# The products behind the tensor pass: made with features as rows in a stage of their own, or with nodes as rows inside the next stage's normalised table

## The chip, the cores and the metric

The kernel runs on one core of a Trainium2 chip. The metric is the device time of one execution in microseconds (us). Three runs of the kernel before gave 4099.24, 4104.77 and 4106.22 us; the median is 4104.77 us.

## The reference

Four graph networks run one after the other over 6250 nodes of 128 features and 100000 edges, each followed by a residual sum and a layer norm over the features of a node. The change lies between the first and the second. Cut to what matters, with x a matrix of nodes by features:

```python
# end of the first network, behind its sum over edges (agg)
out = node_attr * (x @ W_sc) * c1 + node_attr * (agg @ W_l2) * c2
x = layernorm(x + out)                       # per node, over its 128 features
# begin of the second network
table = concat(x @ W_msg + b_msg, x @ W_att[:d] + b_att)   # 129 columns, gathered per edge later
```

node_attr is one number for each node. The sum over edges has two halves of 128 features each, so three products of 128 by 128 are added up: one of x and one of each half.

## The kernel before, in words

Six large regions of on-chip memory, X, A, B, C, D and E, hold 128 partitions by 6400 columns of float32. In X, A and B a column is a node and a partition a feature: X holds the features, A and B the two halves of the sum over edges. The 6250 nodes are padded to 6272, which are 49 blocks of 128.

The program is a row of stages. Each is a block with a list of instructions per engine, and the engines meet at its end. The order within an engine is written out by hand; semaphores join the engines. Around the change the stages are:

1. The tensor pass (the sum over edges), `tensor_pass`. At the end of SyncE's list it issues two large loads: `node_attributes` (lines 3029 and 1105) spreads the row of 6272 node attributes over all 128 partitions of C, 3136 KB, and `features` (lines 3030 and 1109) loads x into X, 3136 KB, once E and X have been stored as parts of the dense matrix and are free.
2. `features_end` (line 3090): VectorE clears the padding of X, then SyncE waits for both loads.
3. `tensor_post_phase` (lines 2453 to 2496, "tpost"): 14 chunks of 448 nodes. TensorE multiplies weight matrices (stationary, 128 by 128) with 448 columns of X, A and B (moving) into one PSUM tile, so a row of the result is a feature. VectorE multiplies that by the attributes in C (line 2489, into `scaled`) and adds it to X in place (line 2494). SyncE issues ten small loads (`gate_loads` and `slot_loads`) at its start.
4. A wait for `gate_loads`, and one small addition `gsum` (line 3115) in a block of its own.
5. `norm_product_phase` under the name "tab1" (lines 456 to 670): 7 groups of 7 blocks of nodes. TensorE transposes a group of X into `turned` (line 554), so a partition is a node. VectorE takes the mean and variance of each node (`statistics`, lines 597 and 601) and factors (`factors`, lines 607 and 609); ScalarE takes the root (line 522) and normalises into `rows` (line 531). TensorE transposes back (`turn_back`, line 563), ScalarE copies that into X (line 518, `restored`), and TensorE multiplies each block of X (stationary) with the 129 columns of the message weights (`multiply`, lines 575 and 577) into `product`, which has one buffer. VectorE adds the bias into `found` (`evacuate`, lines 625 and 628) and SyncE stores it in the table (line 665). GpSimd clears A and E meanwhile (line 512). TensorE's order is turn(i), turn_back(i-2), multiply(i-3); VectorE's is evacuate(i-4), statistics(i), factors(i); ScalarE's is normalise(i-1), root(i), restore(i-2).
6. The gated pass over edges, which gathers from the table. It starts when the last part of the table has landed.

A float32 product is two LDWEIGHTS and two MATMUL instructions in the trace; a float32 transpose is one of each.

Of the kernel before, what the change touches and what calls it, by code (L numbers as in the profile page):

```python
# [28 lines left out]
P = 128  # L29
# [426 lines left out]
def norm_product_phase(nc, name, X, table, ident, eps, rhs, bias, plus=None, parts=None, rest=None, clear=(),  # L456
                       loads=None, room_free=()):

# [3 lines left out]
    with Scope(nc, name) as s:  # L462
# [3 lines left out]
        found = s.sb("found", [P, 2, SUB, width]) if parts is None else rest  # L466
        stage = s.sb("stage", [P, 2, W]) if plus is not None else None
        turned, back, product = s.ps("turned", [P, 2, 1024]), s.ps("back", [P, 1024]), s.ps("product", [P, 1024])
        staged, flipped, counted, aggregated = (s.sem(n) for n in ("staged", "flipped", "counted", "aggregated"))
# [6 lines left out]
        @block.gpsimd  # L476
        def _(pool):
            def add(i):

                if i >= 2:  # L480
                    pool.wait_ge(flipped, i - 1)
                nc.gpsimd.tensor_tensor(stage[:, i % 2, :], X[:, i * W:(i + 1) * W], plus[:, i * W:(i + 1) * W],
                                        ALU.add).then_inc(staged, 1)

            def first_term(i):
                c = i % 2

                if i >= 2:
                    pool.wait_ge(stored[c], 16 * (i // 2))
                if i == 0:  # L490
                    for sem, value in room_free:
                        pool.wait_ge(sem, value)
                pool.wait_ge(evacuated, i + 1)
                nc.gpsimd.tensor_copy(parts[:, c, :, 0, :], found[:, c, :, :]).then_inc(first_made, 1)

            def second_term(i):
                pool.wait_ge(rest_made, i + 1)
                nc.gpsimd.tensor_copy(parts[:, i % 2, :, 1, :], found[:, i % 2, :, :]).then_inc(second_made, 1)

            pieces = [region[:, region.shape[-1] * i // count:region.shape[-1] * (i + 1) // count]  # L500
                      for i in range(count) for region in clear]
            if plus is not None:
                add(0)
            for i in range(count + 4):
                if plus is not None and i + 1 < count:
                    add(i + 1)
                if parts is not None and 0 <= i - 4 < count:
                    first_term(i - 4)
                    second_term(i - 4)
                if i < count:  # L510
                    for piece in pieces[i * len(clear):(i + 1) * len(clear)]:
                        nc.gpsimd.memset(piece, 0.0)

        @block.scalar
        def _(act):
# [8 lines left out]
            def normalise(i):  # L524
# [5 lines left out]
                for b in range(SUB):  # L530
                    ins = nc.scalar.activation(rows[:, c, b, :], turned[:, c, b * P:(b + 1) * P], ACT.Identity,
                                               bias=nm[:, c, b:b + 1], scale=rs[:, c, b:b + 1])
# [11 lines left out]
        def _(pe):  # L544
            def turn(i):
                c = i % 2

                if i >= 2:
                    pe.wait_ge(normed, i - 1)
                if plus is not None:  # L550
                    pe.wait_ge(staged, i + 1)
                for b in range(SUB):
                    nodes = X[:, i * W + b * P:i * W + (b + 1) * P] if plus is None else stage[:, c, b * P:(b + 1) * P]
                    ins = nc.tensor.transpose(turned[:, c, b * P:(b + 1) * P], nodes, ident[:])
                ins.then_inc(flipped, 1)
# [33 lines left out]
        def _(dve):  # L589
            def statistics(i):  # L590
# [3 lines left out]
                if i >= 2:  # L594
                    dve.wait_ge(normed, i - 1)
                for b in range(SUB):
                    ins = nc.vector.bn_stats(stats[:, c, b, :], turned[:, c, b * P:(b + 1) * P])
                ins.then_inc(counted, 1)
# [58 lines left out]
        def _(sp):  # L657
            if loads is not None:
                loads.issue(sp)
            for i in range(count):  # L660
                c = i % 2
# [1790 lines left out]

def tensor_post_phase(nc, X, aggs, lhs, attr_bc, loads):

    with Scope(nc, "tpost") as s:
        acc = s.ps("acc", [P, 2, 512])
        scaled = s.sb("scaled", [P, 2, CHUNK])
        summed, weighed, added = s.sem("summed"), s.sem("weighed"), s.sem("added")
        block = s.block()

        @block.sync
        def _(sp):
            for load in loads:
                load.issue(sp)

        @block.tensor
        def _(pe):
            def body(i):
                for c in range(2):
                    n = i * 2 + c  # L2470

                    if holds_back(n - 1):
                        pe.wait_ge(weighed, n - 1)
                    for k, region in enumerate([X] + aggs):
                        ins = nc.tensor.matmul(acc[:, c, 0:CHUNK], lhs[k], cols(region, n * CHUNK, CHUNK),
                                               start=(k == 0), stop=(k == len(aggs)))
                    ins.then_inc(summed, 1)
            looped(pe, CHUNKS // 2, body)

        @block.vector  # L2480
        def _(dve):
            def body(i):
                for c in range(2):
                    n = i * 2 + c
                    dve.wait_ge(summed, n + 1)

                    if holds_back(n - 1):
                        dve.wait_ge(added, n - 1)
                    nc.vector.tensor_tensor(scaled[:, c, :], acc[:, c, 0:CHUNK], cols(attr_bc, n * CHUNK, CHUNK),
                                            ALU.mult).then_inc(weighed, 1)  # L2490
                for c in range(2):
                    n = i * 2 + c
                    dve.wait_ge(weighed, n + 1)
                    nc.vector.tensor_tensor(cols(X, n * CHUNK, CHUNK), cols(X, n * CHUNK, CHUNK), scaled[:, c, :],
                                            ALU.add).then_inc(added, 1)
            looped(dve, CHUNKS // 2, body)


def gru_phase(nc, X, agg, H, hidden_r, hidden_n, w, stats, slot_sums, slot_idx, inv_count, ident, room):
# [468 lines left out]
def gnn_kernel(nc, inp, out):  # L2968
# [3 lines left out]
    with sbuf:  # L2972
# [41 lines left out]
        with ExitStack() as st:  # L3014
            def w(name, shape):
                return st.enter_context(nc.sbuf_tensor(name, shape, F32))
            wsc, wa, wb = w("wsc", [P, P]), w("wa", [P, P]), w("wb", [P, P])
            early = st.enter_context(ExitStack())

            def early_w(name, shape, dt=F32):  # L3020
                return early.enter_context(nc.sbuf_tensor(name, shape, dt))
            wl1, fc1, fc2 = early_w("wl1", [P, P]), early_w("fc1", [BASIS, HID]), early_w("fc2", [HID, P])
            attr_col = early_w("attr_col", [P, BLOCKS])
            edge_attr = D[:, 0:TILES * 4]
# [3 lines left out]
            attributes = Loads(nc, "attributes", [(edge_attr, inp["edge_attr"])])  # L3028
            node_attributes = Loads(nc, "node_attributes", [(C[:, 0:NP], inp["attr_row"].broadcast_to([P, NP]))])
            features = Loads(nc, "features", [(X[:, 0:NP], inp["x_T"])])  # L3030
# [47 lines left out]
                                pieces=pieces, rows=first_rows,  # L3078
                                behind_stage=E[:, REGION - GROUP_TILES * MUL:], attributes=node_attributes, features=features, room=D[:, TILES * 4:TILES * 4 + 2 * GROUP_TILES * P],
                                build=(0, (0, len(NEAR_RUNS)), build_key, build_low, offsets, build_same, build_iota,  # L3080
# [4 lines left out]
            with Scope(nc, "features_end") as s:  # L3085
# [3 lines left out]
                def _(dve):  # L3089
                    nc.vector.memset(X[:, NP:REGION], 0.0)  # L3090
            node_attributes.await_all()
            features.await_all()

            with ExitStack() as st:
# [12 lines left out]
                slot_loads = Loads(nc, "slot", [(src, inp["src"]), (dst, inp["dst"]), (before, inp["dst_before"])])  # L3107
                tensor_post_phase(nc, X, [A, B], [wsc[:], wa[:], wb[:]], C, [gate_loads, slot_loads])
                gate_loads.await_all()
                with Scope(nc, "gsum") as s:  # L3110
# [3 lines left out]
                    def _(dve):  # L3114
                        nc.vector.tensor_tensor(gsum[:], gb[:, 0:2], gb[:, 3:5], ALU.add)
                t1 = dram("table_gate", (NP, P + 1))
                norm_product_phase(nc, "tab1", X, t1, ident, eps, wmsg[:], bmsg, clear=[A[:], E[:]])
                msg.close()
# [112 lines left out]
def host_layout(inputs):  # L3231
# [61 lines left out]
    attr[:N_NODES] = g["node_vec1"][:, 0]  # L3293
    o["attr_row"], o["attr_col"] = attr[None, :], attr.reshape(BLOCKS, P).T

# [61 lines left out]
```

## Time and profile before

| what | value |
|---|---|
| median of three runs | 4104.77 us |
| profiled execution, its own time | 4103.71 us |
| its span, first to last instruction | 4101.8 us |
| mean granted TensorE clock | 0.867 of full |
| TensorE matmul / weight load busy | 78% / 56% of the span |
| VectorE / GpSimd / ScalarE busy | 57% / 66% / 30% |
| stage 3 (tpost), 1149.05 to 1184.80 us | 35.75 us |
| stage 5 (tab1) to its last evacuation, 1185.9 to 1230.3 us | 44.4 us |

The shares are means over stages with different limits. The change touches about 2% of the span, so the stretch from 1133 to 1236 us is read by itself, in order of time. In a row of the timeline the bracket at the end says how long the engine was idle before the instruction, and what released it.

### The profile page before, as it was taken

How to read it: one execution, taken by the hardware profiler on the slowest of the kernel's cores; microseconds unless marked ns; L12 is line 12 of the kernel's file. 1: busy time of each engine (PE TensorE's matmuls, PEld its weight loads, DVE VectorE, ACT ScalarE, POOL GpSimd, SP SyncE). 2: the span in 40 equal slices, each digit the busy share in tenths (PEclk: the TensorE clock that was granted, in tenths of full speed). 3: DMA queues.
4: the chain of work that ended last, by engine and by line, in shares of the span. 5: the costliest groups of instructions: out<-in, count | busy, mean ns of one | idle time of the engine just before them, and what ended most of it. 6: DMA issues, size and time to landing. Idle time of an engine off the chain costs nothing. (4 is left out here: it accounts for less than half of the span.)

```text
span 4101.8 us, 70326 instructions
## 1 busy us (share of the span) xinstructions
PE 3214.3 (78%) x23528; PEld 2287.9 (56%) x23529; DVE 2348.8 (57%) x7900; ACT 1234.0 (30%) x2830; POOL 2713.2 (66%) x2717
## 2 busy tenths in 40 slices
PE   3787788888777888845544458997999889997997
PEld 3666666766655565523322235555666666675554
DVE  5787788998746676666667672335233343334223
ACT  2333344445424554343322340003111121112112
POOL 3777777777617677457747746754777577775774
PEclk7899999999988999865555569998999999998998
DMA  4535455567835554213344549974999679996995
GB/s 150 111 81 107 100 113 111 119 128 139 148 123 136 130 141 122 60 51 82 81 94 83 112 99 301 291 221 143 305 304 299 217 263 305 306 301 207 297 291 184
DMA packets 527966, 702.81 MB, mean 171 GB/s; under 512 B 71097, under 2 KB 419400, under 8 KB 526836
## 3 DMA queue, kind: packets, MB, share of 16 engines
q1 hardware_dynamic: 419956, 436.30, 38.8%
q0 software_dynamic: 107648, 261.94, 22.8%
q8 instruction: 195, 3.19, 0.3%
q14 instruction: 167, 1.37, 0.1%
HBM read 579.27 MB, written 118.69 MB: 170 GB/s over the span
## 5 line engine op out<-in xcount | busy, mean ns | idle before, releaser
L1730 POOL DMA_INDIRECT pass_rows<-table_sage,src_idx x1040 | 998.5, 960 | 353.5 <-issue 298.6
L1120 POOL DMA_INDIRECT first_rows<-table_tensor,src_idx x768 | 764.5, 995 | 285.8 <-issue 227.1
L1779 PE MATMUL pass_dense_ps<-x 128*128 128x512 f16 x3528 | 603.6, 327 | 31.5 <-DMA x<-table_sage 29.7
L2824 POOL DMA_INDIRECT sort_rows<-table_sort,slot_idx x392 | 400.8, 1022 | 171.6 <-issue 157.4
L1779 PE MATMUL pass_dense_ps<-rb 128*128 128x512 f16 x2646 | 467.1, 332 | 29.8 <-DMA rb<-table_sage 25.5
L1779 PEld LDWEIGHTS pass_dense_ps<-x 128*128 128x128 bf16 x3528 | 335.5, 98 | 244.6 <-DMA x<-table_sage 31.6
L1374 POOL DMA_INDIRECT pass_rows<-table_gate,src_idx x314 | 330.6, 1053 | 165.7 <-issue 90.2
L1207 PE MATMUL pass_sums_ps<-pass_hot,pass_prod_a 128*128 128x128 f32 x1568 | 238.2, 299 | 172.4 <-DVE rb L1224 170.6
L1779 PEld LDWEIGHTS pass_dense_ps<-rb 128*128 128x128 bf16 x2646 | 229.1, 98 | 236.4 <-DMA rb<-table_sage 24.3
L1858 DVE TENSOR_TENSOR pass_scaled_sums<-pass_sums_ps,rc 128x52 f32<-128x52 f32 (+16 forms) x316 | 56.9, 222 | 516.1 <-PE pass_sums_ps L1821 471.6
L1207 PEld LDWEIGHTS pass_sums_ps<-pass_hot,pass_prod_a 128*128 128x128 f32 x1568 | 207.6, 205 | 224.2 <-DVE rb L1224 211.6
L1468 PE MATMUL pass_dense_ps<-pass_weighted,rd 128*128 128x512 f32 (+1 forms) x588 | 236.8, 550 | 71.2 <-DVE pass_weighted L1559 71.1
L1137 ACT ACTIVATE pass_hidden<-pass_hidden_ps 100x512 f32<-100x512 f32 x198 | 118.1, 597 | 564.6 <-PE pass_hidden_ps L1174 564.5
L1858 DVE TENSOR_TENSOR rb<-pass_sums_ps,rc 128x66 f32<-128x66 f32 (+10 forms) x104 | 24.2, 232 | 391.6 <-PE pass_sums_ps L1821 384.0
L2739 PE MATMUL sort_counts_ps<-sort_hot_key,sort_hot_low 128*128 128x512 bf16 x340 | 143.6, 561 | 116.9 <-DVE sort_hot_key L2718 86.7
L1207 PE MATMUL pass_sums_ps<-pass_hot,rd 128*128 128x128 f32 x1568 | 224.7, 290 | 0.0
L1184 PE MATMUL pass_weight_ps<-fc,pass_hidden 100*128 100x128 f32 x1576 | 217.7, 283 | 0.0
L1821 PE MATMUL pass_sums_ps<-pass_hot,pass_rows 128*128 128x62 bf16 (+15 forms) x5040 | 199.2, 193 | 22.1 <-issue 14.0
L1468 PEld LDWEIGHTS pass_dense_ps<-pass_weighted,rd 128*128 128x128 f32 x588 | 117.9, 211 | 168.0 <-issue 87.7
L1821 PEld LDWEIGHTS pass_sums_ps<-pass_hot,pass_rows 128*128 128x128 bf16 x5040 | 189.7, 97 | 36.6 <-issue 28.1
L1207 PEld LDWEIGHTS pass_sums_ps<-pass_hot,rd 128*128 128x128 f32 x1568 | 208.6, 207 | 0.0
L1184 PEld LDWEIGHTS pass_weight_ps<-fc,pass_hidden 100*128 100x128 f32 x1576 | 202.5, 199 | 10.8 <-issue 2.1
(387 smaller groups left out, 6379.0 us busy)
## 6 DMA issues: line engine op xcount, KB each, us to landing
rb<-dense SPq DMA_DIRECT2D x196, 288.0 KB, 3.5
x<-dense SPq DMA_DIRECT2D x294, 192.0 KB
x<-table_sage SPq DMA_DIRECT2D x294, 192.0 KB
dense<-re SPq DMA_DIRECT2D x10, 3136.0 KB, 23.4
rb<-dense SPq DMA_DIRECT2D x98, 309.5 KB, 3.6
pass_counts<-dense SPq DMA_DIRECT2D x147, 192.0 KB
rb<-table_sage SPq DMA_DIRECT2D x294, 96.0 KB, 4.2
dense<-x SPq DMA_DIRECT2D x6, 3136.0 KB
```

The lines of the kernel that those rows point to most:

```text
L1120: nc.gpsimd.indirect_dma_start(rows[:, h, t, :], None, table, bass.IndirectOffsetOnAxis(ap=idx[:, at:at + 1], axis=0)).then_inc(gathered[h ...
L1137: nc.scalar.activation(hidden[:, q % 2, :], hidden_ps[0:HID, :], ACT.Silu, scale=1.0 / math.sqrt(BASIS)).then_inc(hidden_made, 1)
L1184: ins = nc.tensor.matmul(weight_ps[:, r, t * P:(t + 1) * P], hidden[:, r, t * P:(t + 1) * P], extra["w_fc2"], start=True, stop=True)
L1207: ins = nc.tensor.matmul(sums[:, a * WIN:(a + 1) * WIN], prod[:, r, t, :], hot[:, r, t, :], start=(t == 0), stop=(t == GROUP_TILES - 1))
L1374: nc.gpsimd.indirect_dma_start(rows[:, h, t, :], None, table, bass.IndirectOffsetOnAxis(ap=idx[:, at:at + 1], axis=0)).then_inc(gathered[h ...
L1468: ins = nc.tensor.matmul(dense_ps[:, at:to], messages[:, k, 0:P], weighted[:, n % 2, at:to], start=(b == 0), stop=(b == BLOCKS - 1))
L1730: nc.gpsimd.indirect_dma_start(rows[:, h, t, :], None, table, bass.IndirectOffsetOnAxis(ap=idx[:, at:at + 1], axis=0)).then_inc(gathered[h ...
L1779: ins = nc.tensor.matmul(dense_ps[:, a * bank_cols + at:a * bank_cols + to], table_ring[:, k, from_table:from_table + P], counts_ring[:, k ...
L1821: ins = nc.tensor.matmul(sums[:, r, a * P:a * P + reach], rows[:, h, t, at:at + P], hot[:, r, t, 0:reach], start=(t == 0 and part == 0), s ...
L1858: ins = nc.vector.tensor_tensor(scaled_sums[:, a, 0:reach], sums[:, r, a * P:a * P + reach], cols(inv_count, start, reach), ALU.mult)
L2739: ins = self.nc.tensor.matmul(self.counts[:, at:at + wide], self.hot_low[:, (t // G) % 2, t % G, :], self.hot_key[r][:, at:at + wide], sta ...
L2824: nc.gpsimd.indirect_dma_start(rows[:, b, j, :], None, table, bass.IndirectOffsetOnAxis(ap=slot_idx[:, at:at + 1], axis=0)).then_inc(gathe ...
```

## The change

tensor_post_phase is gone, and so is its stage. The stage "tab1" takes its work over by a new argument `mixed`: in turn(i), TensorE no longer transposes seven blocks of X; for each block it makes three products, with the block of X, A or B (128 features by 128 nodes) as the stationary operand and the weight matrix (128 columns) as the moving one. The result is in `turned` with nodes as partitions. VectorE then makes, for each of the seven blocks, `kept` = `turned` times the attribute of the node (one number for each partition, `attr_col`) plus x with nodes as rows; the statistics and ScalarE's normalising read `kept` in on-chip memory instead of `turned` in PSUM. turn(i) waits for `mixed_made` of i-2 instead of `normed` of i-2. x with nodes as rows comes from the host as a further input of the same size as the old load and is loaded into C in place of the spread attributes. GpSimd clears a part of A and E only after the turns that read it. The ten small loads are issued at the start of tab1, and gsum stands behind tab1 instead of ahead of it. The arguments for the load are in the same place of SyncE's order as before.

```diff
@@ norm_product_phase, GpSimd
                 if i < count:
+                    if mixed is not None:
+                        pool.wait_ge(flipped, min(i + 2, count))
                     for piece in pieces[i * len(clear):(i + 1) * len(clear)]:
@@ ScalarE, normalise
                 for b in range(SUB):
-                    ins = nc.scalar.activation(rows[:, c, b, :], turned[:, c, b * P:(b + 1) * P], ACT.Identity,
+                    nodes = turned[:, c, b * P:(b + 1) * P] if mixed is None else kept[:, c, b, :]
+                    ins = nc.scalar.activation(rows[:, c, b, :], nodes, ACT.Identity,
@@ TensorE, turn
-                if i >= 2:
+                if i >= 2 and mixed is None:
                     pe.wait_ge(normed, i - 1)
+                if i >= 2 and mixed is not None:
+                    pe.wait_ge(mixed_made, i - 1)
...
-                for b in range(SUB):
+                for b in range(SUB if mixed is not None else 0):
+                    for k, (region, weights) in enumerate(mixed["terms"]):
+                        ins = nc.tensor.matmul(turned[:, c, b * P:(b + 1) * P], region[:, i * W + b * P:i * W + (b + 1) * P], weights,
+                                               start=(k == 0), stop=(k == len(mixed["terms"]) - 1))
+                for b in range(SUB if mixed is None else 0):
@@ VectorE, statistics
+                if mixed is not None:
+                    for b in range(SUB):
+                        n = i * SUB + b
+                        ins = nc.vector.scalar_tensor_tensor(kept[:, c, b, :], turned[:, c, b * P:(b + 1) * P], mixed["scale"][:, n:n + 1],
+                                                             mixed["rows"][:, n, :], ALU.mult, ALU.add)
+                    ins.then_inc(mixed_made, 1)
+                    dve.wait_ge(mixed_made, i + 1)
                 for b in range(SUB):
-                    ins = nc.vector.bn_stats(stats[:, c, b, :], turned[:, c, b * P:(b + 1) * P])
+                    nodes = turned[:, c, b * P:(b + 1) * P] if mixed is None else kept[:, c, b, :]
+                    ins = nc.vector.bn_stats(stats[:, c, b, :], nodes)
@@ gnn_kernel
-            node_attributes = Loads(nc, "node_attributes", [(C[:, 0:NP], inp["attr_row"].broadcast_to([P, NP]))])
+            feature_rows = Loads(nc, "feature_rows", [(C[:, 0:NP], inp["x_rows"])])
...
-                tensor_post_phase(nc, X, [A, B], [wsc[:], wa[:], wb[:]], C, [gate_loads, slot_loads])
-                gate_loads.await_all()
+                t1 = dram("table_gate", (NP, P + 1))
+                norm_product_phase(nc, "tab1", X, t1, ident, eps, wmsg[:], bmsg, clear=[A[:], E[:]], loads=gate_loads, more_loads=[slot_loads],
+                                   mixed=dict(terms=[(X, wsc[:]), (A, wa[:]), (B, wb[:])], scale=attr_col,
+                                              rows=C[:, 0:NP].rearrange("p (b f) -> p b f", f=P)))
                 with Scope(nc, "gsum") as s:
...
-                norm_product_phase(nc, "tab1", X, t1, ident, eps, wmsg[:], bmsg, clear=[A[:], E[:]])
```

TensorE at the start of the stage behind the tensor pass. Before (L2475 is tpost, acc its PSUM tile; L554 the transposes of tab1, ident the identity):

```order
L2466 UNCONDITIONAL_BRANCH
L2475 MATMUL tpost_acc_ps<-x,wsc 128x448
L2475 MATMUL tpost_acc_ps<-ra,wa 128x448
L2475 MATMUL tpost_acc_ps<-rb,wb 128x448
...
L543 UNCONDITIONAL_BRANCH
L554 MATMUL tab_turned_ps<-ident,x 128x128 x21
L563 MATMUL tab_back_ps<-ident,tab_rows 128x128 x7
```

After (L560 are the products of turn(i), ra and rb are A and B):

```order
L547 UNCONDITIONAL_BRANCH
L560 MATMUL tab_turned_ps<-wsc,x 128x128
L560 MATMUL tab_turned_ps<-wa,ra 128x128
L560 MATMUL tab_turned_ps<-wb,rb 128x128
...
L573 MATMUL tab_back_ps<-ident,tab_rows 128x128 x7
```

The 42 products with 448 columns have moved into the place of the 49 transposes, as 147 products with 128 columns: 21 for each group.

VectorE at the same place. Before (L2489 and L2494 are tpost, of 448 columns; L597 the statistics):

```order
L2489 TENSOR_TENSOR tpost_scaled<-tpost_acc_ps,rc 128x448 x2
L2494 TENSOR_TENSOR x<-x,tpost_scaled 128x448 x2
...
L3115 TENSOR_TENSOR gsum<-gb 128x2
L238 UNCONDITIONAL_BRANCH
L588 UNCONDITIONAL_BRANCH
L597 BN_STATS tab_stats<-tab_turned_ps 128x6 x7
L601 BN_AGGR tab_mv<-tab_stats 128x2 x7
```

After (L609 is the new join, rc is C with x as rows; L615 the statistics):

```order
L598 UNCONDITIONAL_BRANCH
L609 SCALAR_TENSOR_TENSOR tab_kept<-tab_turned_ps,attr_col,rc 128x128 x7
L615 BN_STATS tab_stats<-tab_kept 128x6 x7
L619 BN_AGGR tab_mv<-tab_stats 128x2 x7
L625 RECIPROCAL tab_rs<-tab_sd 128x7
L627 SCALAR_TENSOR_TENSOR tab_nm<-tab_mv,tab_rs 128x7
```

VectorE's 28 operations on 448 columns are gone, seven on 128 columns stand ahead of each group's statistics, and gsum is no longer on the way into tab1.

## Rows read from the trace of the kernel before

**Rows 1.** The stretch by windows: busy time of each engine, clock, DMA share.
```profile
core 0: us, PE busy (x) PEld busy (x) DVE busy (x) ACT busy (x) POOL busy (x), PEclk, DMA share, GB/s
1149.05:1184.80 35.75, 33.88 (x84) 16.82 (x84) 16.21 (x28) 0.00 (x0) 0.00 (x0) 0.94 0.24 85
1185.90:1230.30 44.40, 36.04 (x294) 34.42 (x294) 24.80 (x126) 26.21 (x64) 11.29 (x14) 0.92 0.22 64
```
**Rows 2.** Timeline, start and end of tpost: start us, us, engine, line.
```profile
1149.09 1.83 PE L2475 MATMUL tpost_acc_ps<-x,wsc 128*128 128x448 f32 x2 [15.45 <-PEq L238]
...
1183.66 1.15 DVE L2494 TENSOR_TENSOR x<-x,tpost_scaled 128x448 f32 x2
1185.51 0.16 DVE L3115 TENSOR_TENSOR gsum<-gb 128x2 f32<-128x2 f32 x1 [0.70 <-PEq L238]
1185.93 0.86 POOL L512 MEMSET ra<- 128x914 f32 x1 [67.55 <-POOLq L238]
```
**Rows 3.** Timeline of weight loads in the tensor pass, clock near full.
```profile
1000.60 0.97 PEld L1207 LDWEIGHTS pass_sums_ps<-pass_hot,pass_prod_a 128*128 128x128 f32 x8
1001.49 0.97 PEld L1207 LDWEIGHTS pass_sums_ps<-pass_hot,rd 128*128 128x128 f32 x8
1002.38 0.75 PEld L1184 LDWEIGHTS pass_weight_ps<-fc,pass_hidden 100*128 100x128 f32 x6
```
**Rows 4.** Timeline of one cycle of tab1 on TensorE.
```profile
1206.05 0.96 PE L554 MATMUL tab_turned_ps<-ident,x 128*128 128x128 f32 x7
1206.85 0.93 PE L563 MATMUL tab_back_ps<-ident,tab_rows 128*128 128x128 f32 x7
1210.65 0.96 PE L554 MATMUL tab_turned_ps<-ident,x 128*128 128x128 f32 x7
```
**Rows 5.** Windows: clock at tpost's start, and in tab1.
```profile
1149.00:1153.50 4.50, 4.41 (x7) 2.20 (x8) 0.00 (x0) 0.00 (x0) 0.00 (x0) 0.53 0.45 127
1189.00:1193.00 4.00, 0.53 (x3) 0.53 (x4) 2.73 (x19) 3.04 (x9) 4.00 (x6) 0.73 0.00 0
1193.00:1197.00 4.00, 4.00 (x19) 3.64 (x18) 2.34 (x17) 3.16 (x9) 4.00 (x6) 0.50 0.01 4
1216.00:1230.00 14.00, 10.90 (x94) 10.27 (x91) 3.86 (x7) 3.30 (x7) 0.00 (x0) 1.00 0.35 100
```
**Rows 6.** Timeline behind the last turn of tab1, all engines.
```profile
1211.91 1.48 DVE L597 BATCH_NORM_STATS2 tab_stats<-tab_turned_ps 128x6 f32<-128x128 f32 x7
1213.42 0.58 DVE L601 BATCH_NORM_AGGREGATE tab_mv<-tab_stats 128x2 f32<-128x6 f32 x7
1214.03 0.30 ACT L522 ACTIVATE tab_sd<-tab_mv,eps 128x7 f32<-128x7 f32 x1 [1.06 <-DVE tab_mv L601]
1214.24 0.90 ACT L518 ACTIVATE x<-tab_back_ps 128x896 f32<-128x896 f32 x1
1215.26 0.96 PE L563 MATMUL tab_back_ps<-ident,tab_rows 128*128 128x128 f32 x7
1216.66 0.49 PE L575 MATMUL tab_product_ps<-wmsg,x 128*128 128x128 f32 x2 [0.44 <-DVE tab_found L628]
1230.09 0.16 DVE L628 TENSOR_TENSOR tab_found<-tab_product_ps,bmsg 128x7 f32<-128x7 f32 x1
1235.08 0.34 SPq L1360 DMA_DIRECT2D pass_counts<-dense  x1
```
**Rows 7.** Timeline of VectorE in a later pass, reading PSUM.
```profile
3861.08 0.35 DVE L1878 SCALAR_TENSOR_TENSOR ra<-pass_own_ps,sage_decoded_b,ra 128x128 f32<-128x128 f32 x1
3861.34 0.43 DVE L1846 TENSOR_TENSOR pass_hot<-sage_iota_half,rb 128x272 bf16<-128x272 f16 x1
```
**Rows 8.** DMA issues of 1105 to 1149 us: queue, size, us to landing.
```profile
rc<-in_attr_row SPq DMA_DIRECT2D x1, 3136.0 KB, 35.4
x<-in_x_T SPq DMA_DIRECT2D x1, 3136.0 KB, 15.0
```
**Rows 9.** Window with no TensorE work, ahead of tpost.
```profile
1134.00:1149.00 15.00, 0.00 (x0) 0.00 (x0) 0.23 (x2) 0.00 (x0) 0.00 (x0) 0.57 0.82 347
```
**Rows 10.** TensorE's waits of 1700 to 2100 us, one row: us, times, longest.
```profile
PE tab_blank_ps_ps L2628 <- PEq L238: 5.5, 1, 5.5
```

More of the change, by code:

```diff
@@ L456, in norm_product_phase @@
 def norm_product_phase(nc, name, X, table, ident, eps, rhs, bias, plus=None, parts=None, rest=None, clear=(),
-                       loads=None, room_free=()):
+                       mixed=None, more_loads=(), loads=None, room_free=()):
     SUB = 7
@@ L467, in norm_product_phase @@
         stage = s.sb("stage", [P, 2, W]) if plus is not None else None
+        kept, mixed_made = (s.sb("kept", [P, 2, SUB, P]), s.sem("mixed_made")) if mixed is not None else (None, None)
         turned, back, product = s.ps("turned", [P, 2, 1024]), s.ps("back", [P, 1024]), s.ps("product", [P, 1024])
@@ L659, in _ @@
                 loads.issue(sp)
+            for more in more_loads:
+                more.issue(sp)
             for i in range(count):
@@ L2450, in far_pass @@
     far.gathers[turn] += (WINDOWS - 1 + GROUPS) * T * 16
[L2453 to L2496, printed above, removed]
 def gru_phase(nc, X, agg, H, hidden_r, hidden_n, w, stats, slot_sums, slot_idx, inv_count, ident, room):
@@ L3017, in gnn_kernel @@
             wsc, wa, wb = w("wsc", [P, P]), w("wa", [P, P]), w("wb", [P, P])
+            attr_col = w("attr_col", [P, BLOCKS])
             early = st.enter_context(ExitStack())
@@ L3022, in gnn_kernel @@
             wl1, fc1, fc2 = early_w("wl1", [P, P]), early_w("fc1", [BASIS, HID]), early_w("fc2", [HID, P])
-            attr_col = early_w("attr_col", [P, BLOCKS])
             edge_attr = D[:, 0:TILES * 4]
@@ L3078, in gnn_kernel @@
                                 pieces=pieces, rows=first_rows,
-                                behind_stage=E[:, REGION - GROUP_TILES * MUL:], attributes=node_attributes, features=features, room=D[:, TILES * 4:TILES * 4 + 2 * GROUP_TILES * P],
+                                behind_stage=E[:, REGION - GROUP_TILES * MUL:], attributes=feature_rows, features=features, room=D[:, TILES * 4:TILES * 4 + 2 * GROUP_TILES * P],
                                 build=(0, (0, len(NEAR_RUNS)), build_key, build_low, offsets, build_same, build_iota,
@@ L3090, in _ @@
                     nc.vector.memset(X[:, NP:REGION], 0.0)
-            node_attributes.await_all()
+            feature_rows.await_all()
             features.await_all()
@@ L3115, in _ @@
                         nc.vector.tensor_tensor(gsum[:], gb[:, 0:2], gb[:, 3:5], ALU.add)
-                t1 = dram("table_gate", (NP, P + 1))
-                norm_product_phase(nc, "tab1", X, t1, ident, eps, wmsg[:], bmsg, clear=[A[:], E[:]])
                 msg.close()
@@ L3293, in host_layout @@
     attr[:N_NODES] = g["node_vec1"][:, 0]
-    o["attr_row"], o["attr_col"] = attr[None, :], attr.reshape(BLOCKS, P).T
+    o["attr_col"] = attr.reshape(BLOCKS, P).T
+    o["x_rows"] = x_T.T.reshape(BLOCKS, P, P).transpose(1, 0, 2).reshape(P, NP)
     l1, sc, l2a, l2b = (np.zeros((P, P), f32) for _ in range(4))
```

## The prediction

> **What bounds the kernel now.** The shares of the page are means over 4100 us, so I read the stretch around the change: first the windows of busy time, then the timeline in order of time, then the DMA issues. The windows show two stages one after the other [rows 1]. In tpost TensorE is busy 33.9 of 35.75 us and everything else waits for it. In tab1 it is busy 36.0 of 44.4 us. The timeline shows that nothing overlaps the two: tpost begins at 1149.09, VectorE's last addition there begins at 1183.66 and ends 1.15 us later, gsum comes at 1185.51, and tab1 begins at 1185.93 [rows 2]. The gated pass begins at 1235.08, 4.8 us after tab1's last evacuation at 1230.25 (start plus duration), because it needs the table's last store [rows 6]. So what counts is the time from 1149.06 to the last evacuation, 81.2 us, all of it on the path: later stages start when this one ends. Ahead of it TensorE is idle from 1134 to 1149 [rows 9], while the load of X lands [rows 8].
>
> **The change part by part.** I follow TensorE, since it is the engine with the most work in both stages.
>
> The pace of the new products. The trace has the same shape already: float32, 128 by 128 stationary, 128 columns moving, several added into one tile. Eight weight loads start at 1000.60, the next eight at 1001.49, the next group at 1002.38 [rows 3]. That is 0.89 us for 8, or 0.111 us for one pair of instructions, and a product is two pairs: 0.2225 us. A group of 7 blocks with 3 products is 21 × 0.2225 = 4.67 us. All 147 are 32.7 us. That is no less than the TensorE time they replace, so the gain does not come from fewer product cycles. It comes from dropping 49 transposes, from one stage start less, and from filling TensorE's holes in tab1.
>
> The cycle. In the middle of tab1 one cycle on TensorE (turn, turn_back, multiply) takes 1210.65 − 1206.05 = 4.60 us, of which the seven transposes are 1206.85 − 1206.05 = 0.80 [rows 4]. What is left, 3.80, stays (0.80 turn_back, 3.00 multiply). The new cycle is 3.80 + 4.67 = 8.47 us.
>
> Does another engine become slower than that? VectorE's new join reads PSUM, a number per partition and a second tensor; an operation of exactly that kind starts 0.26 us before the next one [rows 7]. Seven are 6 × 0.26 + 0.35 = 1.9 us. With statistics 1.5 and aggregate 0.6 [rows 6], the evacuation and the small factors, about 1.8 together, VectorE needs some 6 us of each 8.47 cycle; before, its work in the two stages was 16.2 + 24.8 us [rows 1], now it is 24.8 + 7 × 1.9 = 38. ScalarE's work does not change (26.2 us over seven cycles, 3.7 each). TensorE is the bound and waits for neither in the middle: turn(i) needs the join of i−2, two cycles back, and restore(i−3), which stands behind root(i−1) on ScalarE, ends about 5.6 us after turn(i−1) while TensorE needs it after 8.47. The added wait of GpSimd holds back only its clearing, 11.3 us of work that ends some 4 us behind the last turn, under the tail.
>
> The start. tpost's first 4.4 us ran at the half level, 1.2 GHz (0.53 granted over 4.5 us), after an idle stretch, and then at full [rows 5, 9]. The new stage begins after the same idle stretch with the same kind of work, so I give it the same 4.4 us: 20 pairs at 0.222, and the other 22 pairs of turn(0) at 0.111 = 2.45. turn(0) ends at 1149.06 + 6.9 = 1155.9. turn(1) and turn(2) follow at 4.67 each: 1165.3. turn(3) has turn_back(0) ahead of it (0.80): 1170.7. turn(4), turn(5) and turn(6) are three full cycles of 8.47: 1196.1. turn_back(0) needs normalise(0) at 1165.3; join, statistics, aggregate and root take 4.4 us from 1155.9 on, and ScalarE's whole work for a cycle is 3.7, so that is ready about a microsecond before, and I see no hole. Before, such a hole stood in tab1: the stretch 1189 to 1193 had 0.5 us of TensorE work, and the 4 us behind it ran at 0.50 [rows 5]. Since turn(i) no longer waits for ScalarE's normalising, this goes.
>
> The tail. Before, from the end of turn(6) (1210.65 + 0.80 = 1211.45 [rows 4]) to the start of multiply(4) it took 5.2 us, and from there to the last evacuation 13.6 [rows 6]. The first part grows: behind turn(6) stand now 0.15 to hand over, 1.9 of join, 0.1, 1.5 statistics, 0.6 aggregate, 0.4 root, 0.95 restore(4), 0.15, then 0.8 of turn_back(5); VectorE's evacuate(3), behind factors(6), ends at about the same moment. Sum 6.6 us. The second part does not change. The last evacuation ends at 1196.1 + 6.6 + 13.6 = 1216.3, against 1230.25: 13.9 us earlier. gsum now lies between tab1 and the gated pass; from gsum to the next stage's first instruction was 0.42 us [rows 2], which I put on the path. The gain is 13.5 us.
>
> The loads. The load of C moves the same 3136 KB, but out of 3136 KB of memory instead of one row of 25 KB read 128 times. Both lots of data share the queue's last 15 us, at 347 GB/s [rows 8, 9], which is 5.2 MB: 3.2 of X and 2.0 of C. If C had been through by then, X would land in 3.2 / 0.347 = 9.3 us, 5.7 earlier. If nothing of C had been through, 1.2 MB more would stand there, 3.6 us later. The trace does not show the new load; the nearest row is that of X, with the very layout of the new one, and the sizes are equal: I take zero and keep −5.7 and +3.6. The ten small loads were issued at the start of tpost and are issued at the start of tab1, the same moment; multiply(0) needs them some 20 us later.
>
> The profiled execution took 4103.71, so it should become 4090.2; it stands 1.1 below the median of 4104.77, which becomes **4091.3 us**.
>
> **The rivals.** (a) Weight loads are not hidden, and the kernel is slower. A product with 448 columns has a long matmul to hide its weight load; one with 128 has a short one. If in turn(i) each weight load waited for the matmul ahead of it, a pair would cost twice its 0.111, and the 294 pairs 32.7 us more: 4124. The point of decision is 13.5 / 294 = 0.046, a pair at 0.157 us. Against it stand the rows of the tensor pass, where pairs of just this shape go at 0.111 [rows 3]. The Trainium skill (TensorE: Matmul & The Clock Gate, section Part 3: Packing small matmuls — row/col tiling) speaks for this rival: it says that a weight load overlaps with matmuls in flight only when the two are in different row groups, and these products all use the full array. By that rule the time would be the 4124 above; the trace does not bear it out in the tensor pass.
>
> (b) The work moves and most of the gain is eaten, so that the time stays within 0.2%: the new straight list of TensorE is fetched while the ten small loads fill the queues, or the clock falls in the tail. For the first, a stage that starts with such a hole cost up to 5.5 us once [rows 10]. For the second, TensorE now waits 1.9 us behind multiply(3), where before it waited 0.44 [rows 6] and the clock stayed at 1.00 [rows 5]; at half level for some 4 us it would lose 2 to 4. Either with the load at +3.6 gives 4091.3 + 3 + 3.6 or so, 4096 to 4102. Against it: the tail held full clock in spite of three waits.
>
> (c) The load of C out of the way early: X lands 5.7 us sooner, 4085.6. For it, reading one row 128 times may be slow; against it, nothing in the rows says that the reading side is the limit.
>
> **How the numbers follow.** Forecast 70%, (b) 18%, (c) 6%, (a) 4%, and 2% for anything else. The forecast's own spread: 0.004 on the pair is 1.2 us, the start at half level for 2 us more or less is 1, the join 1, and the runs themselves spread over 7 us in three. The range 4084 to 4101 takes in (c), most of (b) and leaves (a) out. Faster by over 0.2% means below 4096.6, about what a measurement of this kernel can tell from no change: the forecast nearly whole, (c), and a part of (b), 80%. Within 0.2%: 15%. Slower: 5%.
>
> **What would show it.** In the profile after: no stage between the loads and tab1; turned's products in groups of 21 starting 8.5 us apart with 4.7 for each group; the clock at 1.00 from about 1153.5 on to the end of tab1; the join at 0.26 from start to start; the last evacuation near 1216 and the gated pass at 1221.5. The start of the stage at 1149 shows the loads' term. A group of 21 that takes over 6.6 us, or a hole of TensorE ahead of a turn, would make the prediction wrong.

## The result, and the profile after

| | before | changed |
|---|---|---|
| median of 22 runs, same chips | 4103.54 us | 4093.31 us |
| ratio, 95% interval | | 0.9979 (0.9973 to 0.9986) |
| profiled execution's span | 4101.8 us | 4096.1 us |
| start of the stage behind the loads | 1149.05 | 1146.08 |
| start of the gated pass | 1235.08 | 1227.97 |
| the stretch between | 86.03 us | 81.89 us |

The kernel is 10.2 us faster (interval 6 to 11 us). The forecast was 4091.3: 13.5 us below the median of three runs that was known then, 12.2 below the median of 22 here. But in the profiled execution only 86.03 − 81.89 = 4.1 us of it lie in the stretch that the change touches. The stage's start comes 3.0 us earlier, behind a pass that was not changed.

The timeline of the changed kernel on TensorE's weight loads and, in the second block, VectorE's first two joins (start us, us, engine, line; brackets are idle time ahead; rows left out are marked), to be read against [rows 2 to 4]:

```profile
1146.09 0.50 PEld L560 LDWEIGHTS tab_turned_ps<-wsc,x 128*128 128x128 f32 x2 [10.29 <-issue]
...
1176.53 0.80 PEld L573 LDWEIGHTS tab_back_ps<-ident,tab_rows 128*128 128x128 f32 x7
...
1185.11 0.80 PEld L573 LDWEIGHTS tab_back_ps<-ident,tab_rows 128*128 128x128 f32 x7
...
1189.01 0.30 PEld L560 LDWEIGHTS tab_turned_ps<-wsc,x 128*128 128x128 f32 x2
1189.23 0.30 PEld L560 LDWEIGHTS tab_turned_ps<-wa,ra 128*128 128x128 f32 x2
...
1193.69 0.80 PEld L573 LDWEIGHTS tab_back_ps<-ident,tab_rows 128*128 128x128 f32 x7
```

```profile
1153.43 1.90 DVE L609 SCALAR_TENSOR_TENSOR tab_kept<-tab_turned_ps,attr_col,rc 128x128 f32<-128x128 f32 x7 [14.45 <-PE tab_turned_ps L560]
...
1158.12 1.90 DVE L609 SCALAR_TENSOR_TENSOR tab_kept<-tab_turned_ps,attr_col,rc 128x128 f32<-128x128 f32 x7
```

A product takes 1189.23 − 1189.01 = 0.22 us, a group of 21 takes 1193.69 − 1189.01 = 4.68, a cycle 1185.11 − 1176.53 = 8.58 (forecast 0.2225, 4.67, 8.47). turn(6) ends at 1193.69, 47.6 us after the stage began; forecast were 47.0. Up to there the sum holds. What it missed comes behind that: the granted clock of TensorE falls from 1.00 to 0.50 (its two levels, 2.4 and 1.2 GHz). "Falls" means this from here on, and "holds" that it stays at 1.00. The tail of the changed kernel on the timeline, beside [rows 6]:

```profile
1194.01 1.90 DVE L609 SCALAR_TENSOR_TENSOR tab_kept<-tab_turned_ps,attr_col,rc 128x128 f32<-128x128 f32 x7 [2.73 <-PE tab_turned_ps L560]
1195.94 1.45 DVE L615 BATCH_NORM_STATS2 tab_stats<-tab_kept 128x6 f32<-128x128 f32 x7
...
1198.24 0.90 ACT L521 ACTIVATE x<-tab_back_ps 128x896 f32<-128x896 f32 x1
...
1199.19 1.75 PE L573 MATMUL tab_back_ps<-ident,tab_rows 128*128 128x128 f32 x7 [1.44 <-ACT x L521]
...
1222.54 0.16 DVE L646 TENSOR_TENSOR tab_found<-tab_product_ps,bmsg 128x7 f32<-128x7 f32 x1
```

The windows of the same stretch (busy time of each engine, clock in the third figure from the end), beside the last row of [rows 5]:

```profile
1193.00:1197.00 4.00, 4.00 (x38) 4.00 (x37) 2.96 (x13) 0.26 (x1) 2.97 (x4) 1.00 0.21 63
1197.00:1201.00 4.00, 2.56 (x17) 2.47 (x16) 2.42 (x14) 2.96 (x8) 0.30 (x1) 0.73 0.05 14
...
1203.00:1222.00 19.00, 17.24 (x82) 17.00 (x80) 2.80 (x5) 0.92 (x1) 0.00 (x0) 0.50 0.17 49
```

TensorE waits 1.44 us for restore(4), its clock falls from 1.00 to 0.50 in that wait, and it stays there to the end of the stage: seven transposes take 1.75 us instead of the 0.96 of [rows 6]. From multiply(4), at 1200.74, to the last evacuation, at 1222.70, it is 22.0 us, where it was 13.6 before. From there to the gated pass it is 5.27 us, 0.44 more than before: gsum.

The loads moved as much as they did, and as fast, beside [rows 8]:

```profile
rc<-in_x_rows SPq DMA_DIRECT2D x1, 3136.0 KB, 34.9
x<-in_x_T SPq DMA_DIRECT2D x1, 3136.0 KB, 14.7
```

### The profile page after: what moved, and what is told of

Read it like the earlier page. It is cut to its first block and busy times, and to the rows that moved or that the text cites. A ratio compares the mean times of both kernels' runs of the same rounds, so it can differ in the third digit from the quotient of the medians.

```text
span 4096.1 us, 70420 instructions
## 1 busy us (share of the span) xinstructions
PE 3206.5 (78%) x23578; PEld 2309.0 (56%) x23690; DVE 2345.7 (57%) x7921; ACT 1237.1 (30%) x2830; POOL 2715.7 (66%) x2717
## 5 line engine op out<-in xcount | busy, mean ns | idle before, releaser
L2713 PE MATMUL sort_counts_ps<-sort_hot_key,sort_hot_low 128*128 128x512 bf16 (+4 forms) x323 | 138.9, 566 | 122.6 <-DVE sort_hot_key L2692 90.4
```

The costliest lines, as they stand in the source:

```text
L2713: ins = self.nc.tensor.matmul(self.counts[:, at:at + wide], self.hot_low[:, (t // G) % 2, t % G, :], self.hot_key[r][:, at:at + wide], sta ...
```

## The experiments

"Stretch" is from the stage's first load issue to the gated pass's first. Medians are compared only within one chip.

"Behind multiply(3)" is the place of the wait just shown, between multiply(3) and multiply(4).

| run | stretch, us | clock behind multiply(3) | median, us | ratio to the kernel before (95%) |
|---|---|---|---|---|
| before, before_2 | 86.0, 89.7 | holds, holds | | |
| changed: first profile | 81.9 | falls | 4093.31 | 0.9979 (0.9973 to 0.9986) |
| after_again | 82.3 | falls | 4106.25 | 0.9974 (0.9962 to 0.9985) |
| after_3 | 82.3 | falls | 4127.0 | 0.9980 (0.9970 to 0.9990) |
| after_4 | 72.4 | holds | 4118.8 | 0.9976 (0.9963 to 0.9988) |
| fill9 | 73.7 | holds | 4107.02 | 0.9974 (0.9965 to 0.9983) |
| early | 74.3 | holds | 4103.28 | 0.9971 (0.9962 to 0.9981) |
| before_hole | 95.3 | falls | 4124.3 | 1.0015 (1.0005 to 1.0025) |
| filltail | 73.0 | holds | 4120.27 | 0.9967 (0.9954 to 0.9980) |
| rows_load | 86.6 | holds | 4133.2 | 1.0002 (0.9991 to 1.0014) |
| best | 72.1 | holds | 4116.56 | 0.9971 (0.9960 to 0.9982) |
| two_terms (one run) | 79.7 | falls | 4118.6 | |
| join_twice (one run) | 86.4 | falls, comes back | 4124.41 | |

The kernel before had a median of 4117.05 us on the chip of after_again, fill9, early and before_hole, 4132.21 on that of after_3, before_2 (one run, 4123.71), filltail and rows_load, and 4126.44 on that of after_4, best, two_terms and join_twice.

**The changed kernel again.** No edit.

> The changed kernel once more, with a second profile. Theory (the hole): behind multiply(3) of tab1 TensorE waits about 1.4 us for restore(4), its clock falls to half, and the four pieces of work behind it run at half level until the stage ends, 8.8 us longer than forecast. Then the second profile shows the same fall at the same place, and the stage from its first product to the last evacuation takes 76.6 us again. Rival (chance of the moment): the fall depends on when the stage begins against the chip's own timing; then the second profile may show 1.00 through the tail and the stage takes about 68 us.

The second profile is like the first: the wait of 1.44 us, then seven transposes in 1.76 us, 82.3 us in all.

**fill9.** TensorE gets work where it would wait:

```diff
+                if mixed is not None and i == count - 1:
+                    for _ in range(9):
+                        nc.tensor.matmul(turned[:, 1, W:W + P], ident[:], ident[:], start=True, stop=True)
```

> The changed kernel with nine products of the identity with itself behind multiply(3) of the last group, written into unused columns, 9 x 0.2225 = 2.0 us of TensorE work where it would wait 1.4 us. Theory (the hole): the clock stays at 1.00, the tail shrinks by 8.8 us and pays at most 0.6 us for the filling: 8 us less than the changed kernel in each run in which that falls, 4085 us. Rival (the mixture of transposes and products with one column is what lets the clock fall): no change of the clock, the time 0.6 to 1 us longer than the changed kernel's.

```profile
1217.00:1222.00 5.00, 5.00 (x48) 5.00 (x47) 1.28 (x4) 4.09 (x9) 0.00 (x0) 1.00 0.31 92
1222.00:1228.00 6.00, 4.30 (x37) 3.98 (x37) 2.33 (x4) 0.92 (x1) 0.00 (x0) 1.00 0.26 77
1228.00:1234.00 6.00, 4.29 (x28) 4.21 (x28) 1.17 (x2) 0.00 (x0) 0.00 (x0) 0.66 0.26 77
```

In these windows the clock holds behind multiply(3) and through two more groups; it falls behind the wait of 1.26 us ahead of multiply(6). The stretch is 8.6 us shorter than in after_again's profile. The median is not: 4107.02 against 4106.25 us.

**early.** The wait is made shorter instead of filled:

```diff
+                if mixed is not None and i == count - 1:
+                    restore(i - 2)
                 if i < count:
                     root(i)
...
+                if mixed is not None and i == count - 1:
+                    evacuate(i - 3)
                 if i < count:
                     factors(i)
```

The later calls of these two, in their old places, are left out for this group (not shown).

> The changed kernel with two steps of the last group put earlier: ScalarE's restore(4) ahead of root(6), and VectorE's evacuate(3) between the aggregate and the factors of group 6. TensorE's turn_back(5) then follows multiply(3) at once, and multiply(4) comes about 1 us earlier, with one wait of about 0.9 us ahead of it instead of 1.4. Theory (the hole) : if 0.9 us is short enough the clock holds and the time falls by 9 to 10 us; if not, by 1 us. Rival (the mixture of work): the clock falls anyway, 1 us less.

```profile
1206.97 0.49 PE L587 MATMUL tab_product_ps<-wmsg,x 128*128 128x128 f32 x2 [0.53 <-DVE tab_found L648]
...
1210.96 0.98 PE L575 MATMUL tab_back_ps<-ident,tab_rows 128*128 128x128 f32 x7 [0.71 <-ACT x L521]
...
1216.23 0.68 PE L587 MATMUL tab_product_ps<-wmsg,x 128*128 128x128 f32 x2 [1.26 <-DVE tab_found L648]
```

Waits of 0.53 and 0.71 us pass at full clock (0.98 us for seven transposes); behind the one of 1.26 the products slow down. The kind of work is the same as in the changed kernel, so it is not what lets the clock fall. The median is 3.0 us under after_again's, with intervals that overlap.

**before_hole.** The reverse, in the kernel before: nine statistics more ahead of the last group's.

```diff
+                if name == "tab1" and i == count - 1:
+                    for n, b in enumerate([*range(SUB), 0, 1]):
+                        nc.vector.bn_stats(spare[:, n, :], turned[:, c, b * P:(b + 1) * P])
```

(The allocation of `spare` is not shown.)

> The kernel before with nine more statistics of 128 columns, into a tile that nothing reads, ahead of the statistics of tab1's last group: 9 x 0.2 = 1.8 us of VectorE work. By its timeline TensorE then waits for restore(4) about 1.5 us behind multiply(3), where it waited 0.44 us. Theory (the hole): the clock, which stayed at 1.00 in this tail, falls to half, and the time grows by 1.5 us for the wait and 7 to 8 us for the tail: about 9 us, 4112. Rival (a matter of the new stage, or of its moment): 1.5 us and no more, the clock at 1.00.

```profile
1233.65 0.98 PE L564 MATMUL tab_back_ps<-ident,tab_rows 128*128 128x128 f32 x7 [1.57 <-ACT x L519]
...
1240.24 1.73 PE L564 MATMUL tab_back_ps<-ident,tab_rows 128*128 128x128 f32 x7
```

TensorE waits 1.57 us between multiply(3) and multiply(4), where it waited 0.44. The seven transposes right behind the wait still take 0.98 us, the next seven 1.73: the old stage's tail falls too. The stretch grows by 9.3 us against the first profile of before, of which 1.1 are the wait, and the median by 7.3 us (interval 2 to 10). So these profiles show it both ways: the wait that was made longer was followed by the fall, and the ones that were filled or made shorter were not.

**after_3, before_2.** The same two kernels again on a further chip.

> The changed kernel a third time, as the base for filltail on the same chip. In its profiles so far tab1 and the way to the gated pass take 82 us (86.0 before), because the clock falls in the tail, while the median time falls by 10 to 11. Theory (the tail falls in the profiled moment only sometimes): a third profile may show the tail at 1.00, with 73 to 74 us. Rival (it always falls, and the rest of the 10 us comes from elsewhere): 82 us again.

> The kernel before, for a second profile beside those of the changed kernel. Theory (the parts ahead of and behind the stage are the same and only scatter): the stage is 86.0 us again and holds the clock in its tail; the start of the stage lies anywhere in the 1146 to 1166 us that all the kernels together show. Rival (the new inputs and the new layout of memory make the tensor pass faster): its stage starts later than in all profiles of the changed kernel of the same chip by 5 us or more.

```profile
1246.25 0.66 PE L575 MATMUL tab_product_ps<-wmsg,x 128*128 128x128 f32 x2 [1.26 <-DVE tab_found L628]
```

The changed kernel falls for the third time. The kernel before does not always hold to its end either: behind its last wait, ahead of multiply(6), the row above takes 0.66 us instead of 0.49, the clock is at 0.50 from there on, and the stretch is 89.7 us. Its stage starts at 1168.6 us, that of after_3 at 1170.3 and that of filltail at 1173.0 on the same chip, so the tensor pass is not seen to be faster for the change, and the 3.0 us of the first pair of profiles are most likely scatter.

**filltail.** As fill9, with 7, 2 and 6 filling products behind multiply(3), (4) and (5).

> The changed kernel with filling products (identity by identity, into unused columns) for all three waits of TensorE in the tail: 7 behind multiply(3), 2 behind multiply(4), 6 behind multiply(5). Theory (waits let the clock fall): the clock stays at 1.00 to the end of tab1, and the stage up to the gated pass takes 71.5 to 72.5 us instead of 82; the kernel is 10 us faster than the changed kernel wherever that one's tail is slow. Rival (the tail's slow pace is given back later or is an effect of some runs only): the stage is as short, and the time within 3 us of the changed kernel's.

The stretch is 73.0 us, 9.3 less than in after_3; the clock holds to the end of the stage, past the last evacuation. The median is 6.7 us under after_3's, with only six runs, and the intervals overlap.

**rows_load.** The kernel before with the change's load alone; its products are scaled by the wrong numbers.

```diff
-            node_attributes = Loads(nc, "node_attributes", [(C[:, 0:NP], inp["attr_row"].broadcast_to([P, NP]))])
+            node_attributes = Loads(nc, "node_attributes", [(C[:, 0:NP], inp["x_rows"])])
```

> The kernel before, but with x by rows loaded into C in place of the spread attributes, so the products are scaled by the wrong numbers; everything else is as before. This is the change's load alone. Theory (the load costs what it did): the time of the kernel before within 3 us, X landing some 15 us after its issue. Rival (reading one row of 25 KB 128 times was slow, or more memory is read now): the median moves by 3.6 us up or 5.7 us down.

1.0 us above the kernel before, ratio 1.0002 (0.9991 to 1.0014), X landing 15.3 us after its issue. The load's term is zero within 6 us; the 5.7 us of rival (c) are outside. The 3.6 us of the other bound lie within the interval of the medians; against them stand the landings, 14.6 to 16.3 us in the eleven profiles with the new load, 14.7 to 16.5 in the three with the old one.

**after_4, best.** The changed kernel once more, and both remedies together (early, with 2, 3 and 6 filling products).

> The changed kernel as the base for best on the same chip. Expected as in its three profiles: 82 us from the start of the stage to the gated pass, the clock at half from about 53 us into the stage on.

> The changed kernel with restore(4) ahead of root(6), evacuate(3) ahead of factors(6), and filling products in what is left of the waits: 2 ahead of multiply(4), 3 behind it, 6 behind multiply(5). Theory (waits let the clock fall, and the tail is a chain): the clock at 1.00 to the end of the last multiply, the stage 71 to 72 us against 82, and the time 8 to 10 us below the changed kernel's. Rival (the clock falls for the kind of work): falls near the last multiply as in early, 74 us.

after_4 missed its expectation, and is the most telling run. Its TensorE rows and windows:

```profile
1225.96 0.98 PE L573 MATMUL tab_back_ps<-ident,tab_rows 128*128 128x128 f32 x7 [1.44 <-ACT x L521]
1229.82 0.96 PE L573 MATMUL tab_back_ps<-ident,tab_rows 128*128 128x128 f32 x7
1231.22 0.49 PE L585 MATMUL tab_product_ps<-wmsg,x 128*128 128x128 f32 x2 [0.44 <-DVE tab_found L646]
```

```profile
1225.00:1229.00 4.00, 3.04 (x28) 3.05 (x28) 1.45 (x4) 4.00 (x10) 0.00 (x0) 1.00 0.35 104
1229.00:1233.00 4.00, 3.56 (x32) 3.32 (x31) 1.17 (x2) 1.31 (x2) 0.00 (x0) 1.00 0.26 76
```

The same program waits the same 1.44 us, and this time the clock holds. So a wait of this length came ahead of every fall at this place but does not settle it; what else does is open. The stretch is 72.42 us, 13.6 us less than the 86.03 of before, where the prediction said 13.5. best comes to 72.1 us and a median 2.2 us below after_4's, which the runs cannot tell apart.

**two_terms, join_twice.** Is TensorE the bound up to turn(6)? two_terms leaves out the product of B, so its result is wrong; join_twice makes each join once more, into a tile that nothing reads.

```diff
-                                   mixed=dict(terms=[(X, wsc[:]), (A, wa[:]), (B, wb[:])], scale=attr_col,
+                                   mixed=dict(terms=[(X, wsc[:]), (A, wa[:])], scale=attr_col,
```

> The changed kernel without the product of B (the second half of the sum over edges is left out). 49 x 0.2225 = 10.9 us less of TensorE work, all of it ahead of the tail. Theory (TensorE's products are the bound up to turn(6)): turn(6) ends 10.9 us earlier after the start of the stage, at 36.7 instead of 47.6. Rival (ScalarE or VectorE is close behind): a cycle cannot get shorter than VectorE's 6 us or so and the gain is under 8 us.

```diff
+                        nc.vector.scalar_tensor_tensor(spare[:, b, :], turned[:, c, b * P:(b + 1) * P], mixed["scale"][:, n:n + 1],
+                                                       mixed["rows"][:, n, :], ALU.mult, ALU.add)
                         ins = nc.vector.scalar_tensor_tensor(kept[:, c, b, :], ...
```

> The changed kernel with each of VectorE's 49 joins made once more, into a tile that nothing reads: 49 x 0.26 = 12.8 us more VectorE work. Theory (VectorE's join lies under TensorE's products in all groups but the last): turn(6) ends at 47.6 us after the start of the stage as before, and the wait of TensorE behind multiply(3) grows by 1.8, from 1.4 to 3.2 us. Rival (VectorE is on the path in the cycles): turn(6) ends up to 11 us later.

Both expectations failed on when turn(6) ends; the times of their rivals (under 8 us earlier, up to 11 us later) came true. TensorE's first waits in two_terms with two of its full cycles, and VectorE's joins there:

```profile
1183.12 0.99 PE L573 MATMUL tab_back_ps<-ident,tab_rows 128*128 128x128 f32 x7 [1.44 <-ACT tab_rows L535]
...
1190.02 0.99 PE L573 MATMUL tab_back_ps<-ident,tab_rows 128*128 128x128 f32 x7 [2.79 <-ACT x L521]
...
1201.97 0.93 PE L573 MATMUL tab_back_ps<-ident,tab_rows 128*128 128x128 f32 x7
...
1208.99 0.93 PE L573 MATMUL tab_back_ps<-ident,tab_rows 128*128 128x128 f32 x7
```

```profile
1180.15 1.90 DVE L609 SCALAR_TENSOR_TENSOR tab_kept<-tab_turned_ps,attr_col,rc 128x128 f32<-128x128 f32 x7
...
1184.83 1.90 DVE L609 SCALAR_TENSOR_TENSOR tab_kept<-tab_turned_ps,attr_col,rc 128x128 f32<-128x128 f32 x7
```

A group costs VectorE 1184.83 − 1180.15 = 4.68 us, statistics and waits included, just what a group of 21 products costs TensorE. In the first three groups, where TensorE has no multiply yet, the two are level. Without a third of the products TensorE waits there (1.44 and 2.79 us), and behind the second wait its clock falls: from 1191 to 1200 it is at 0.50. turn(6) ends about 45.6 us after the stage began: 2 us earlier, not 10.9. The two waits are 4.2 of the missing 8.9 us; most of the rest, as an estimate, is that stretch at half level. In the full cycles the theory does hold: one takes 1208.99 − 1201.97 = 7.02 us, which is the changed kernel's 8.58 less seven products of 0.2225. With the join doubled the wait stands in the same place, ahead of turn_back(1), and the full cycles keep their 8.58 us:

```profile
1196.40 1.32 PE L574 MATMUL tab_back_ps<-ident,tab_rows 128*128 128x128 f32 x7 [4.77 <-ACT x L522]
...
1218.51 0.93 PE L574 MATMUL tab_back_ps<-ident,tab_rows 128*128 128x128 f32 x7
...
1227.09 0.93 PE L574 MATMUL tab_back_ps<-ident,tab_rows 128*128 128x128 f32 x7
```

turn(6) ends 57.0 us after the stage began, 9.4 later than in the changed kernel; here too the clock is at 0.50 for some time behind the wait. The other half of the expectation came true: the wait behind multiply(3) is 3.25 us.

## Why the prediction was right, and where it was off

- **The product's pace** held: 0.22 us against 0.2225 from [rows 3]. Weight loads are hidden at 128 columns, and rival (a) is out: a group of 21 took 4.68 us, not 9.3. The rule of the Trainium skill that would have made it 9.3 (TensorE: Matmul & The Clock Gate, section Part 3: Packing small matmuls — row/col tiling), that a weight load overlaps with matmuls in flight only in a different row group, is not what these rows show. The same section also lets a weight load pass matmuls in flight when it goes to a background weight buffer, and with that the rows agree.
- **The cycle and the start** held: turn(6) ended after 47.6 us (47.0 forecast). That VectorE lay well under TensorE was right for the full cycles only. A full cycle is 8.58 us with one join and with two, and 7.02 with a third of the products gone. In the first three groups VectorE is level with TensorE (4.69 us from join to join), which cost nothing here; two_terms and join_twice show that there is no margin there.
- **The tail's first part** held: 7.05 us to multiply(4) against 6.6, with turn_back(5) at half level. The wait behind multiply(3) was 1.44 us, not 1.9.
- **The step that failed** is "the second part does not change". It was 22.0 us instead of 13.6 in three of four profiles. Rival (b) had named the mechanism, a fall of the clock behind this wait, but priced it at 2 to 4 us for "some 4 us" at half level. The half level lasted from the wait to the end of the stage, some 24 us, and cost 8.4. The argument against the rival ("the tail held full clock in spite of three waits") rested on waits of 0.44 us twice and 1.26 at the very end. So two signs that the prediction had set failed in the first profile: the clock was not at 1.00 to the end of tab1, and the last evacuation ended 76.6 us after the stage began instead of 67.2. The other half of (b), a hole at the stage's start, did not come: the first products stand there without a wait.
- **gsum** was 0.44 us (0.42 forecast), **the loads** were zero.
- **The sum**: 13.5 us where the clock holds (13.6 in after_4), 4.1, 3.8 and 3.7 against the first profile of before in the other three. Four profiles average 79.7 us; the three of the old stage (with rows_load) average 87.4, because it falls near its end at times. The difference, 7.7 us, is near what the runs show: 8 to 11 us by the four ratios, 5 to 11 by the four differences of medians. That the medians lie between the fast and the slow tail because the executions are a mixture is likely but not shown; in how many of the unprofiled runs the tail is slow was not read. The median came within about 2 us of the forecast while the stretch of that kernel's own profile gained 4.1 us, not 13.5. How near the number came is therefore in part luck.

What stays open: fill9 and best keep the stretch short in their profiles and are not faster than the changed kernel beyond the scatter of runs (means of 11 and 12 runs: 4106.7 ± 1.1 against 4106.1 ± 2.1, and of 12 and 12: 4116.2 ± 1.8 against 4118.2 ± 2.3). early and filltail lie lower by 2.6 and 4.9 us in the mean, each with about 2.7 us of error. The four remedies together are some 2 us better than the changed kernel, where their profiles are 8 to 10 us shorter than a profile that fell. By these numbers the tail would be slow in a quarter or so of the executions (an estimate with a large error, 2 of 8.6 us), where it was slow in three of four profiles. The stretch from the gated pass to the end scatters between 2863 and 2878 us over all profiles, more than what is looked for. That the remedies are worth their 8 us only in the executions with a slow tail would explain it in part; it was not shown.

## What to carry to other kernels

When a stage's work moves into the next one, the sum over the busy engine can be right to half a microsecond and the gain still be lost in the tail: look for each wait of TensorE there that the edit makes longer, and price what follows it at both clock levels. Before an engine is called hidden, take its time for one group against the bound's in the first groups too, where the bound has less to do. Where two profiles of one program differ by a clock level, take several before an effect of a few microseconds is laid to an edit.

## What the runs showed of the hardware

- A wait of TensorE of 1.4 to 1.6 us behind multiply(3) was followed by the half level in five of six executions (after, after_again, after_3, before_hole, two_terms) and not in the sixth, after_4, with the same program as the first three. In the seven profiles with no wait over 1.3 us at that place (before, before_2, rows_load, fill9, early, filltail, best) the clock held there each time. A wait of 1.44 us early in two_terms was passed at full level as well.
- The last wait of the tail, 1.26 us, went either way where the clock was at 1.00 until then: it held behind this wait in before [rows 5], rows_load, after_4 and join_twice, and fell in before_2, fill9 and early.
- Once fallen, the clock stayed at 0.50 for 19 us although TensorE was busy 17.2 of them in the changed kernel's tail. In two_terms it was at 0.50 for 9 us with TensorE busy all the time, and then rose. At the stage's start, with unbroken products of 128 columns, it rose after about 5 us, and in join_twice it came back within the tail.
- A float32 product of 128 by 128 with 128 moving columns took 0.22 us from start to start at full level and 0.43 at half, its weight loads hidden (both kinds of instruction busy 4.00 of 4.00 us from 1193 to 1197 in the changed kernel).
